# Layer 1 of a fused attention kernel: score maxima over 64 rows in paired row halves, attention values in one PSUM bank

### Which function is being tuned?

```python
g_x     = maxpool2(conv1x1(x, g_w, g_b)).reshape(b, CI, -1).transpose(0, 2, 1)   # CI = 64
theta_x = conv1x1(x, theta_w, theta_b).reshape(b, CI, -1).transpose(0, 2, 1)
phi_x   = maxpool2(conv1x1(x, phi_w, phi_b)).reshape(b, CI, -1)
f    = jnp.einsum('bqc,bck->bqk', theta_x, phi_x)      # 9216 queries x 2304 keys a frame
attn = jax.nn.softmax(f, axis=-1)
y    = jnp.einsum('bqk,bkc->bqc', attn, g_x)
W_y  = conv1x1(y.transpose(0, 2, 1).reshape(b, CI, H, W), W_w, W_b)
return W_y * inv + (bn_beta - bn_mean * inv) + x       # inv = bn_gamma * rsqrt(bn_var + eps)
```

### Which lines change?

The maxima contract over the 64 rows of the high part alone: for the first 256 queries of a chunk these are the upper row half of the array, for the second 256 the lower one. A pair takes one query tile of each half against the same 512 keys, and one reduction reads both results from two neighbouring banks. The ten pairs are put in groups of two at key tiles 0, 2, 5, 7 and 10. `mx_ps` gets a fourth bank, which `o_ps` gives up: the low value product is now added to the same 65 columns as the high one, with three matmuls a query tile instead of two. The division reads the sum in PSUM directly. VectorE adds the residual with the batch norm's factor, ScalarE adds the offset and writes `res`, and GpSimd keeps the subtraction alone. `LIFT`, added to every score's exponent, is halved. The transposition of the output moves from key tile 7 to 6.

```diff
+    PAIRS = PARTS // 2
+    GROUP = 2
-    MX = 3
+    MX = 4
+    OW = CI + 1
-    LIFT = 12 * math.log(2.0)
+    LIFT = 6 * math.log(2.0)
...
-        o_ps = ctx.enter_context(nc.psum_tensor("o_ps", [P, 2, 512], F32))
+        o_ps = ctx.enter_context(nc.psum_tensor("o_ps", [P, 512], F32))
...
+        def pairs_of(kt):
+
+            groups = PAIRS // GROUP
+            first, last = (-(-min(slot, PART_SLOTS) * groups // PART_SLOTS) for slot in (kt, kt + 1))
+            return range(first * GROUP, last * GROUP)
...
-                    if kt == 10 and not first:
-                        residual(b, g - 1, chunk.before(i, u), before)
...
-                pe.wait_ge(mx_reduced, use + (1 - MX))
-                key = (part % SUBS) * SUB
+            def max_scores(u, pair, use, keys):
+
+                pe.wait_ge(mx_reduced, use + (2 - MX))
+                key = (pair % SUBS) * SUB
                 width = min(SUB, KEYS - key)
-                pe.matmul(mx_ps[:, at % MX, 0:width], q_hl[:, u, (part // SUBS) * P:(part // SUBS + 1) * P],
-                          keys[:, key:key + width], start=True, stop=True).then_inc(mx_done, 1)
+                for n, (half, some) in enumerate(q_halves):
+                    q = some.start + pair // SUBS * P
+                    mm = pe.matmul(mx_ps[:, use % MX + n, 0:width], q_hl[half, u, q:q + P],
+                                   keys[half, key:key + width], start=True, stop=True)
+                mm.then_inc(mx_done, 2)
...
                 for q in range(QT):
-                    o = o_ps[:, q // 2, (q % 2) * VW:(q % 2 + 1) * VW]
-                    pairs = [(o, prob_high(kt), v_t[:, kt, :]),
-                             (o[:, 0:LO], probs_low[:, kt % RING_P, :], v_t[:, kt, 0:LO])]
-                    for n, (out, part, v) in enumerate(pairs if q < QT - 1 else pairs[::-1]):
+                    o = o_ps[:, q * OW:(q + 1) * OW]
+                    terms = [(o, prob_high(kt), v_t[:, kt, 0:LO]),
+                             (o[:, 0:CI], prob_high(kt), v_t[:, kt, LO:VW]),
+                             (o, probs_low[:, kt % RING_P, :], v_t[:, kt, 0:LO])]
+                    for n, (out, part, v) in enumerate(terms if q < QT - 1 else terms[::-1]):
                         mm = pe.matmul(out, part[:, q * P:(q + 1) * P], v,
-                                       start=(kt == 0 and q % 2 == 0 and n == 0), stop=(kt == KT - 1 and n == 1),
+                                       start=(kt == 0 and q == 0 and n == 0), stop=(kt == KT - 1 and n == 2),
...
                         if not first:
-                            pe.wait_ge(o_copied, g * 2)
+                            pe.wait_ge(y_ready, g)
...
             def take_z(u, g):
-                act.wait_ge(z_done, g + 1)
-                act.wait_ge(res_ready, g + 1)
-                act.activation(z_sb[:, u, :], m_ps[:, :], ACT.Identity, bias=OFFSET, scale=INV).then_inc(z_ready, 1)
+                act.wait_ge(z_ready, g + 2)
+                act.wait_ge(stored[u], (g // UNROLL + 1) * 16)
+                act.activation(res[:, u, :], z_sb[:, u, :], ACT.Identity, bias=OFFSET).then_inc(res_ready, 1)
...
-            def reduce_max(part, use, at):
-                dve.wait_ge(mx_done, use + 1)
-                dve.tensor_reduce(part_max[:, part:part + 1], mx_ps[:, at % MX, 0:min(SUB, KEYS - part % SUBS * SUB)],
-                                  AX.X, ALU.max).then_inc(mx_reduced, 1)
+            def reduce_max(pair, use):
+                tile, sub = divmod(pair, SUBS)
+                dve.wait_ge(mx_done, use + 2)
+                dve.tensor_reduce(part_max[:, :].rearrange("p (half q s) -> p half q s", half=2, s=SUBS)[:, :, tile, sub],
+                                  mx_ps[:, use % MX:use % MX + 2, 0:min(SUB, KEYS - sub * SUB)],
+                                  AX.X, ALU.max).then_inc(mx_reduced, 2)
...
-                dve.tensor_copy(o_sb[:, :, :].rearrange("p (bank q) c -> p bank q c", q=2),
-                                o[:, :, :, LO:VW]).then_inc(o_low, 1)
...
+                o = o_ps[:, 0:QT * OW].rearrange("p (q v) -> p q v", v=OW)
+                dve.reciprocal(o_rec[:, :], o[:, :, CI]).then_inc(o_turned, 1)
+                dve.wait_ge(o_turned, g + 1)
+                dve.tensor_tensor(y_sb[:, :, :], o[:, :, 0:CI],
                                   o_rec[:, :].rearrange("p (q a) -> p q a", a=1).broadcast_to([P, QT, CI]),
                                   ALU.mult).then_inc(y_ready, 1)
+
+            def add_x(b, i, u, g):
+                dve.wait_ge(z_done, g + 1)
+                dve.wait_ge(res_ready, g + 1)
+                dve.scalar_tensor_tensor(z_sb[:, u, :], m_ps[:, :], INV, x_sb[:, b % 2, i * QC:(i + 1) * QC],
+                                         ALU.mult, ALU.add).then_inc(z_ready, 1)
```

More of the change, by code:

```diff
@@ L935, in layer1 @@
         probs_low = sb("probs_low", [P, RING_P, QC], F16)
-        o_sb = sb("o_sb", [P, QT, CI])
         o_rec = sb("o_rec", [P, QT])
@@ L977, in layer1 @@
         pv_done = sem("pv_done")
-        o_low = sem("o_low")
-        o_copied = sem("o_copied")
+        o_turned = sem("o_turned")
         y_ready = sem("y_ready")
@@ L1005, in prob_high, with uses_before @@
             return probs[:, kt % RING_P, :].bitcast(BF16).rearrange("p (n half) -> p n half", half=2)[:, :, 1]
-        def parts_of(kt):
-            return range(min(kt, PART_SLOTS) * PARTS // PART_SLOTS, min(kt + 1, PART_SLOTS) * PARTS // PART_SLOTS)
+        def pairs_of(kt):
+            groups = PAIRS // GROUP
+            first, last = (-(-min(slot, PART_SLOTS) * groups // PART_SLOTS) for slot in (kt, kt + 1))
+            return range(first * GROUP, last * GROUP)
         def at_edge(i):
             return i < UNROLL or i >= CHUNKS - UNROLL
[L1014 to L1023, removed]
+        def uses_before(b, i):
+            conv = min(max(i - UNROLL, 0), CHUNKS - 2 * UNROLL) * len(KV_SLOTS)
+            return b * FRAME_USES + START_USES + i * PARTS + conv
         def chunk_loop(eng, chunk):
@@ L1030, in chunk_loop @@
                 for i in range(CHUNKS):
-                    chunk_group[0] = i // UNROLL
                     chunk(b, b * CHUNKS + i, i, i % UNROLL, i == 0, i if i >= CHUNKS - UNROLL else False)
@@ L1085, in _ @@
                 pool.sem_inc(stored[u], 16)
[L1087 to L1092, removed]
             def chunk(b, g, i, u, first, last):
-                before = (u + UNROLL - 1) % UNROLL
                 for kt in range(KT):
@@ L1099, in chunk @@
                                        ALU.subtract).then_inc(low_done, 1)
-                    if kt == 10 and not first:
-                        residual(b, g - 1, chunk.before(i, u), before)
[L1103 to L1110, removed]
+            chunk.start, chunk.end = lambda: None, lambda b: None
             chunk_loop(pool, chunk)
@@ L1128, in conv_q, with conv_kv @@
                 mm.then_inc(q_done, 1)
-            def max_scores(u, part, use, at, keys):
-                pe.wait_ge(mx_reduced, use + (1 - MX))
-                key = (part % SUBS) * SUB
+            def max_scores(u, pair, use, keys):
+                pe.wait_ge(mx_reduced, use + (2 - MX))
+                key = (pair % SUBS) * SUB
                 width = min(SUB, KEYS - key)
-                pe.matmul(mx_ps[:, at % MX, 0:width], q_hl[:, u, (part // SUBS) * P:(part // SUBS + 1) * P],
-                          keys[:, key:key + width], start=True, stop=True).then_inc(mx_done, 1)
-            def conv_kv(slot, column, use, at):
-                if use is not None:
+                for n, (half, some) in enumerate(q_halves):
[3 more added lines that the diff above has]
+                mm.then_inc(mx_done, 2)
+            def conv_kv(slot, column, use, free=True):
+                if free:
                     pe.wait_ge(mx_reduced, use + (1 - MX))
-                pe.matmul(mx_ps[:, at % MX, 0:CONV], w_kv[:, :],
+                pe.matmul(mx_ps[:, use % MX, 0:CONV], w_kv[:, :],
                           x_sb[:, bass.ds(slot, 1), bass.ds(column, CONV)].rearrange("p a n -> p (a n)"),
@@ L1191, in chunk @@
             def chunk(b, g, i, u, first, last):
-                static = isinstance(last, bool)
-                i_st = i if not static else None
-                uses, at = uses_before(b, i, u)
+                i_st = None if isinstance(last, bool) else i
+                uses = uses_before(b, i)
                 used = 0
@@ L1210, in chunk @@
                             pe.wait_ge(knext_ready, (b + 2) * 4)
[L1211 to L1214, removed]
+                    for pair in pairs_of(kt):
+                        max_scores((u + 1) % UNROLL, pair, uses + used, k_next if i_st == CHUNKS - 1 else k_hi)
+                        used += 2
                     if not at_edge(i) and kt in KV_SLOTS:
@@ L1219, in chunk @@
                         per_group = UNROLL * len(KV_SLOTS)
```

(48 more changed lines are left out.)

### What does the profiler show before the change?

One profiled execution on the slowest core, in us unless ns is written; L12 is line 12 of the kernel. 1 busy time (PEld: TensorE's weight loads), 2 busy tenths in 40 slices (PEclk: granted clock), 3 DMA queues, 4 the chain that ended last, 5 costly groups with the idle time before them and its releaser, 6 DMA issues.

```text
span 5407.8 us, 173211 instructions
## 1 busy us (share of the span) xinstructions
PE 5047.5 (93%) x70922; PEld 3623.0 (67%) x71490; DVE 4302.8 (80%) x9781; ACT 3358.3 (62%) x6660; POOL 3730.5 (69%) x3994
## 2 busy tenths in 40 slices
PE   4999999999999969999999999999999999999998
PEld 3776767777777746666666666666666666666666
DVE  2888888888888867887887877787787787778787
ACT  0666666666666645666666566666666656666656
POOL 1444444444444437888888888888888888888888
PEclk8999999999999989999999999999999999999999
DMA  6666666666666620001001001001001001000000
GB/s 128 132 131 129 131 126 131 128 130 133 130 134 131 130 97 9 13 13 46 13 13 48 13 11 48 13 13 47 12 13 48 13 13 46 13 13 13 13 11 15
DMA packets 620336, 330.63 MB, mean 61 GB/s; under 512 B 583995, under 2 KB 585449, under 8 KB 615273
## 3 DMA queue, kind: packets, MB, share of 16 engines
q1 hardware_dynamic: 619561, 319.60, 26.4%
HBM read 211.25 MB, written 108.28 MB: 59 GB/s over the span
## 4 chain that ended last, share of the span: by engine, by line
PE 46%; DVE 15%; issue 1%; POOL 1%; ACT 0%; DMA 0%; SPq 0%; POOLq 0%; ACTq 0%
PE o_ps L1174 12%; PE st_ps L1163 11%; PE mx_ps L1135 9%; PE st_ps L1161 6%; DVE part_max L1432 6%; PE mx_ps L1142 3%; DVE y_hl L1466 3%; DVE y_sb L1458 2%; PE m_ps L1125 2%; PE m_ps L1188 1%; PE m_ps L1157 1%; DVE o_sb L1454 1%; DVE q_hl L1425 1%; DVE o_sb L1449 1%; DVE q_mx L1427 1%
## 5 line engine op out<-in xcount | busy, mean ns | idle before, releaser
L1098 POOL TENSOR_TENSOR probs_low<-probs 128x512 f16<-128x512 f32 x2592 | 2695.3, 1062 | 525.4 <-ACT probs L1327 481.1
L1432 DVE TENSOR_REDUCE part_max<-mx_ps 128x1 f32<-128x512 f32 (+1 forms) x2900 | 1723.4, 632 | 476.7 <-PE mx_ps L1135 471.2
L1327 ACT ACTIVATE probs<-st_ps 128x512 f32<-128x512 f32 x2592 | 1533.5, 597 | 839.1 <-PE st_ps L1163 794.0
L1163 PE MATMUL st_ps<-q_hl,k_hi 128*128 128x512 f32 x2592 | 1514.6, 584 | 1.5 <-DVE q_mx L1442 1.5
L1174 PE MATMUL o_ps<-v_t,probs 128*128 128x129 f16 x10368 | 1330.0, 223 | 16.9 <-POOL probs_low L1098 16.9
L1174 PEld LDWEIGHTS o_ps<-v_t,probs 128*128 128x128 bf16 x10368 | 930.4, 98 | 534.5 <-issue 304.8
L1174 PE MATMUL o_ps<-v_t,probs_low 128*128 128x65 f16 x10368 | 1027.8, 193 | 0.0
L836 POOL TENSOR_TENSOR probs_low<-probs 128x336 f16<-128x336 f32 x576 | 431.2, 749 | 800.6 <-ACT probs L668 800.6
L1135 PE MATMUL mx_ps<-k_hi,q_hl 128*128 128x512 f32 (+1 forms) x2720 | 877.5, 380 | 42.1 <-DVE part_max L1432 42.1
L1174 PEld LDWEIGHTS o_ps<-v_t,probs_low 128*128 128x128 f16 x10368 | 860.7, 99 | 43.2 <-issue 43.2
L1161 PE MATMUL st_ps<-q_mx,k_lo 128*128 128x512 bf16 x2024 | 774.4, 383 | 3.2 <-DVE q_mx L1442 3.2
(11 more groups left out here) (166 smaller groups left out, 8284.1 us busy)
## 6 DMA issues: line engine op xcount, KB each, us to landing
g_far<-layer_g SPq DMA_DIRECT2D x96, 720.0 KB, 6.1
g_near<-layer_g SPq DMA_DIRECT2D x96, 432.0 KB, 4.8
x_rows<-in_x_dram SPq DMA_DIRECT2D x96, 384.0 KB, 5.6
layer_out<-z_row SPq DMA_DIRECT2D x96, 384.0 KB, 6.6
x_sb<-layer_out SPq DMA_DIRECT2D x32, 1152.0 KB, 9.3
out_dram<-res SPq DMA_DIRECT2D x144, 256.0 KB, 2.0
layer_g<-g_parts SPq DMA_DIRECT2D x96, 288.0 KB, 3.2
gr_win<-rgb_fields_padded SPq DMA_DIRECT2D x480, 33.5 KB
```

Source lines behind the costliest of these rows:

```text
L1098: pool.tensor_tensor(probs_low[:, kt % RING_P, :], probs[:, kt % RING_P, :], prob_high(kt), ALU.subtract).then_inc(low_done, 1)
L1163: pe.matmul(st_ps[:, kt % 2, :], k_hi[:, kt * P:(kt + 1) * P], q_hl[:, u, :], start=False, stop=True).then_inc(st_done, 1)
L1327: act.activation(probs[:, kt % RING_P, :], st_ps[:, kt % 2, :], ACT.Exp).then_inc(exp_done, 1)
L1432: dve.tensor_reduce(part_max[:, part:part + 1], mx_ps[:, at % MX, 0:min(SUB, KEYS - part % SUBS * SUB)], AX.X, ALU.max).then_inc(mx_reduce ...
```

### How long did it take before?

| | before |
|---|---|
| median of 3 runs | 5416.92 us (5410.18 to 5431.09) |
| profiled execution | 5409.54 us, span 5407.8 us, granted TensorE clock 0.985 |
| TensorE matmul busy | 5047.5 us (93% of the span) |
| weight loads busy | 3623.0 us (67%) |
| VectorE busy | 4302.8 us (80%) |
| GpSimd busy | 3730.5 us (69%) |
| ScalarE busy | 3358.3 us (62%) |

### Did it help?

Slower: a run takes 0.69% more time than it did.

The changed kernel takes 5453.67 us (median of 4 runs, 5452.6 to 5468.13), the kernel before 5419.05 us: ratio 1.0069, 95% interval 1.0043 to 1.0095. It is 0.7% slower, where 5115 us was forecast.

A forecast was written before the change was run, and what follows sets the result against it. TensorE was taken to bound each chunk; -2.1 for maxima, -0.4 for waits, +0.2 for value matmuls and +0.2 for later values gave -2.1 us a chunk, -300 us over 144 chunks: 5115 us, range 4990 to 5260.

The forecast's parts named there:

- maxima over row halves: TensorE's maxima matmuls: twenty a chunk become ten pairs, saving 2.1 us a chunk if a pair's halves run side by side.
- three value matmuls for two: TensorE's value matmuls: twelve a key tile instead of eight, counted as 0.01 us more each key tile, 0.2 a chunk.
- the rest: waits for banks, division, GpSimd relieved, fourth bank: Per chunk: 0.4 us saved as waits for maxima shrink, 0.2 us added as the next values wait for the whole division.
- TensorE bounds it: Layer 1's chunks are bound by TensorE, at 0.81 us a key tile without a maximum and 1.04 us with one.
- GpSimd's 19.1 us a chunk, named as the next bound: GpSimd's 18 subtractions of 1062 ns become the next bound; alone bounding a chunk, they set a floor of 4820 us.
- If the two halves run side by side, 2.1 us go: TensorE's maxima: about eighteen full matmuls a chunk, 4.1 us, become ten pairs; side by side, these save 2.1 us.
- The waits shrink, I count 0.4 us: TensorE's waits for maxima, 0.8 us a chunk, shrink as VectorE and GpSimd lose work; 0.4 us a chunk counted.
- The 0.2 us for the next chunk's values: At the chunk change, the next chunk's values wait for the whole division, estimated to add some 0.2 us a chunk.
- The way named for a slower end: TensorE: halves run in turn and narrow matmuls cost extra, adding 2.2 us a chunk, near 5730 us; slower given 0.10.

### Why was the prediction wrong?

The main cause of the slower time is an order on VectorE. The change reduces the maxima two banks at a time and two in a row, 2.35 us without a break, and puts the low part of the transposed output behind two such reductions at key tile 7. TensorE needs that low part for the output convolution at key tile 9 and waits for it in every chunk (the work on 512 queries, 144 times, each in 18 key tiles): 1.35 us before the convolution's weight load, where the kernel before waited 0.53 us. This growth of 0.82 us is more than the 0.29 us by which the chunk became longer. With that one operation moved ahead of the two reductions, and nothing else, the changed kernel took 5268 us instead of 5454, 2.56% below the kernel before. A chunk fell from 23.55 to 22.30 us, so the wait was worth 1.25 us of each chunk, 144 times that or 180 us; some 0.5 us of it the kernel before was paying already. Whether the kernel before would gain from the same move was not run.

The main cause of the missing gain is another: the row halves saved 0.45 us a chunk where 2.1 were forecast, 1.65 of the 2.4 us between forecast and measurement.

Term by term, per chunk (23.26 us before, 23.55 after; forecast -2.1, measured +0.29):

| term | forecast us | measured us | from |
|---|---|---|---|
| maxima over row halves | -2.1 | -0.45 | low part first, with halves 22.30, with all rows 22.75 |
| three value matmuls for two | +0.2 | +0.19 | alone in the kernel before 23.45 |
| output convolution waits longer, behind the reductions | none | +0.82 | waits of the two traces, 0.53 and 1.35 |
| the rest: waits for banks, division, GpSimd relieved, fourth bank | -0.2 | -0.27 | what remains |

The terms come from different kernels, so the last row is an estimate and holds whatever does not add up between them.

- "TensorE bounds it" held in the main. With the wait gone, 0.45 us taken from its stream still showed in the chunk; but its wait for VectorE to free banks of maxima was 96.2 us with halves against 48.2 with all rows, so VectorE's reductions took a part of what the halves saved. GpSimd's 19.1 us a chunk, named as the next bound, were not reached at 22.30 us.
- "If the two halves run side by side, 2.1 us go" is the step of the sum that failed by size. The halves do run side by side: with the lower half's matmul left out altogether the kernel took 5453.81 us, no less than with it. But a group of two pairs takes 0.76 us where four full matmuls take 0.93 us and two would take 0.46. The forecast priced a pair by its streaming alone, and left out what each group pays at its ends: its first load starts 0.51 us after the scores' matmul instead of 0.18 us and is not hidden, and the values' load comes 0.32 us after the last pair instead of 0.23.
- "The waits shrink, I count 0.4 us" looked at the wait for banks, which stayed (105.7 to 97.2 us), and at how much work VectorE loses, not at what stands behind what in its program order. That the sum had no term for the order is the step that turned the sign. In both kernels the low part stands behind reductions: before, behind the one of key tile 8 (0.69 us); changed, behind the two of key tile 7 (1.2 us each). These lines of VectorE's program are not among those printed of the diff.
- The 0.2 us for the next chunk's values, which now wait for the whole division, was an estimate with no row behind it. The wait did not grow: 32.2 us in all from 2400 to 5350 us before, 27.8 us after.
- The way named for a slower end, halves one after the other and 0.12 us more for the values' matmuls in each key tile, did not happen: the halves ran together, and the values' matmuls cost 0.19 us in a whole chunk. The kernel became slower by a way that was not named.

How much of the rest is the waits for banks, the division, the fourth bank or GpSimd was not separated.

### What carries over to other kernels?

When work on an engine that takes it in program order is merged into fewer, longer operations, look for the small operation behind them that another engine waits for; less busy time on that engine says nothing about it. Here one such operation, moved by a few lines, decided between 0.7% slower and 2.6% faster. And price a group of packed matmuls by the time from the matmul before it to the one after it, first load, entry and end included, not by its columns. Here those ends cost about 0.30 us a group, five times a chunk; fewer and longer groups should pay it less often, which no run tried.

### What did the runs show of the hardware?

Two 64-row matmuls in the two row halves cost what one costs (1.18 us from the scores' matmul to the values' load, with two pairs and with two single ones). The first 64-row load of a group started 0.51 us after the start of the scores' matmul, where a float32 load over 128 rows started at 0.18 us. A late load is not special to 64 rows, though: the values' 16-bit load over 128 rows came at 0.42 us in a key tile without maxima. The second pair's loads ran under the first pair's matmuls, in the same row halves (four loads of 0.19 us within 0.30 us of the first one's start).

The Trainium skill, page "TensorEngine Tiling (Array Packing)", section "Key Properties", says that changing the tiling mode drains TensorE; the trace is in keeping with that, with 0.51 us at the entry of a group against 0.18 and 0.42, and 0.32 us at its end against 0.23, but no run shows that it is a drain. The page "TensorE: Matmul & The Clock Gate" of the Trainium skill, Part 3, section "The mechanism", says that a weight load overlaps running matmuls only when its row group differs. The trace does not agree: the load at 0.18 us ran under the scores' matmul, which uses the same rows, and so did the second pair's loads under the first pair's matmuls. The same section of the Trainium skill also lets a load for the background weight buffer go ahead of running matmuls, which would fit both.
